# Three levels of later tiles, and another order of the final stage, in a mixer and mixture-of-experts kernel

### Which function is being tuned?

```python
scores = xt @ gate_w
ew, ei = jax.lax.top_k(scores, K)             # K = 2 of E = 8 experts
ew = jax.nn.softmax(ew, axis=-1)
wE = jnp.sum(ew[None] * (ei[None] == jnp.arange(E)[:, None, None]), axis=-1)
h = gelu(jnp.einsum('td,edf->etf', xt, w1) + b1[:, None, :])
o = jnp.einsum('etf,efd->etd', h, w2) + b2[:, None, :]
y = _layernorm(xt[None] + o, ln_g[:, None, :], ln_b[:, None, :])
out = jnp.einsum('et,etd->td', wE, y)
x = _layernorm(x + out)
```

### What was edited?

The later tiles are listed in three levels (up to groups 3, 5 and 7) and so counted a third time. The y rows of groups 4 and 5 are loaded when 14 batches are stored. In the final stage TensorE takes bias and weighed rows round by round; the payload of rounds 1 to 3 is added by VectorE where it weighs the second row. The transposes of the weights stand ahead of the last batch, the scale chain of round 2 beside that batch, and VectorE's and ScalarE's steps are put in another order.

```diff
-    LEVELS = (QUADS, GROUPS)
+    LEVELS = (QUADS, GROUPS - 2, GROUPS)
+    THIRD_ROUND_BATCHES = -(-(TOP * TOKENS * (GROUPS - 2) // GROUPS // P + E - 1) // BT)
...
+            rows_stored(THIRD_ROUND_BATCHES)
+            for g in range(QUADS, GROUPS - 2):
+                load_rows(g)
             rows_stored(BATCHES)
-            for g in range(QUADS, GROUPS):
+            for g in range(GROUPS - 2, GROUPS):
                 load_rows(g)
...
             def ranks(g):
+                if g == GROUPS - 2:
+                    count_rows(g)
+                    pe.wait_ge(counts_read, 2)
                 pe.wait_ge(chosen_ready, g + 1)
...
             def expert_batch(b, q, turn):
+                if isinstance(b, int) and b == BATCHES - 1:
+                    transpose_weights()
...
             def payload_and_bias(g):
                 h, q = g // QUADS, g % QUADS
-                mm(final[g][:].rearrange("p (j d) -> p j d", d=P), ident, pay[0][:, tiles_of(g), 0:P], start=True, stop=False)
+                if g < OT // TPG:
+                    mm(final[g][:].rearrange("p (j d) -> p j d", d=P), ident, pay[0][:, tiles_of(g), 0:P],
+                       start=True, stop=False)
                 mm(final[g][:], wET[:, h, :], lnb_sb[:, tiles_of(q), :].rearrange("k j d -> k (j d)"),
-                   start=False, stop=False)
+                   start=(g >= OT // TPG), stop=False)
...
-            for g in range(QUADS):
+            for r in range(3):
+                if r == 2:
+                    pe.wait_ge(z_ready, BATCHES * 2)
+                for g in (2 * r, 2 * r + 1):
+                    payload_and_bias(g)
+                for g in (2 * r, 2 * r + 1):
+                    weighed_rows(g)
+            for g in range(GROUPS - 2, GROUPS):
                 payload_and_bias(g)
-            for g in range(QUADS):
-                weighed_rows(g)
-            pe.wait_ge(z_ready, BATCHES * 2)
-            for g in range(QUADS, GROUPS):
-                payload_and_bias(g)
-            for g in range(QUADS, GROUPS):
+            for g in range(GROUPS - 2, GROUPS):
                 weighed_rows(g)
...
             weigh_first(1)
+            weigh_first(2)
             normalise_out(0)
+            weigh_first(3)
             normalise_out(1)
-            weigh_first(2)
-            weigh_first(3)
             normalise_out(2)
...
                 if g == QUADS + 1:
+                    read_counts(2)
                     alone(first_tiles)
-            read_counts(2)
+            read_counts(len(LEVELS))
...
+            third_round_scales = scales(1, 2, 1)
             for b in range(BATCHES):
-                expert_rows(b, b % NB, b // NB, first_half_scales if b >= FIRST_HALF_ROOTS else iter(()))
+                expert_rows(b, b % NB, b // NB, third_round_scales if b == BATCHES - 1 else
+                            first_half_scales if b >= FIRST_HALF_ROOTS else iter(()))
...
-                    ts(row, row, scale[:, t, 1:2], None, ALU.mult).then_inc(t1_ready, 1)
+                    stt(row, row, scale[:, t, 1:2], pay[0][:, t, 0:P], ALU.mult, ALU.add).then_inc(t1_ready, 1)
...
-            for r in (0, 2):
-                if r == 2:
-                    alone(scales(1, 2, 1))
-                    second_scales = scales(2, 3, 1)
-                    for _ in weigh_second(2):
-                        next(second_scales, None)
-                    alone(second_scales)
-                alone(weigh_second(r + 1))
-                alone(second_statistics(r))
-                beside = second_statistics(r + 1)
-                for _ in second_norm_scales(r):
-                    next(beside, None)
-                alone(beside)
-                alone(second_norm_scales(r + 1))
+            def together(one, other):
+                for _ in one:
+                    next(other, None)
+                alone(other)
+
+            alone(third_round_scales)
+            alone(weigh_second(1))
+            alone(second_statistics(0))
+            together(second_norm_scales(0), weigh_second(2))
+            alone(second_statistics(1))
+            together(scales(2, 3, 1), second_norm_scales(1))
+            alone(weigh_second(3))
+            alone(second_statistics(2))
+            together(second_norm_scales(2), second_statistics(3))
+            alone(second_norm_scales(3))
```

More of the change, by code:

```diff
@@ L577, in tokens, with count_rows @@
                 ins.then_inc(tokens_product, 1)
+            def count_rows(groups):
+                pe.wait_ge(dest_ready, TOP * groups)
+                mm(ps_rank[(groups - 1) // QUADS][:, COUNT0:COUNT0 + E], ones[:], seen[:], start=True, stop=True)\
+                    .then_inc(counts_ready, 1)
             def ranks(g):
+                if g == GROUPS - 2:
+                    count_rows(g)
+                    pe.wait_ge(counts_read, 2)
                 pe.wait_ge(chosen_ready, g + 1)
@@ L591, in ranks @@
                    start=False, stop=True).then_inc(ranks_ready, 1)
-            def count_rows(groups):
-                pe.wait_ge(dest_ready, TOP * groups)
-                mm(ps_rank[groups // QUADS - 1][:, COUNT0:COUNT0 + E], ones[:], seen[:], start=True, stop=True).then_inc(counts_ready, 1)
             pe.wait_ge(ident_ready, 1)
@@ L748, in up @@
                 elif b == 1 and h == 1:
-                    pe.wait_ge(counts_read, 2)
+                    pe.wait_ge(counts_read, len(LEVELS))
                 for s in range(2 * h, 2 * h + 2):
@@ L772, in down, with transpose_weights @@
                     ins.then_inc(down_product, 1)
+            def transpose_weights():
+                pe.wait_ge(wE_ready, 1)
+                pe.wait_ge(xbT_ready, BATCHES)
+                for h in range(HALF):
+                    ins = tr(ps_tx[1][:, block_of(h)], wE[:, 0, h * QUADS * TPG:(h + 1) * QUADS * TPG, :]
+                             .rearrange("p t e -> p (t e)"), ident)
+                ins.then_inc(wE_transposed, 1)
             def expert_batch(b, q, turn):
+                if isinstance(b, int) and b == BATCHES - 1:
+                    transpose_weights()
                 if isinstance(b, int) and b == EARLY_BATCHES:
@@ L798, in _ @@
             batches(pe, expert_batch)
[L800 to L805, removed]
             def rows_by_token(first, n, k):
@@ L1290, in read_counts @@
                 dve.wait_ge(counts_ready, n)
-                cp(rows_upto[:, (n - 1) * E:n * E], ps_rank[n - 1][0:1, COUNT0:COUNT0 + E]).then_inc(counts_read, 1)
+                cp(rows_upto[:, (n - 1) * E:n * E], ps_rank[(LEVELS[n - 1] - 1) // QUADS][0:1, COUNT0:COUNT0 + E]).then_inc(counts_read, 1)
             def link(instruction):
@@ L1341, in pad_rows @@
             def pad_rows():
-                dve.wait_ge(counts_read, 2)
+                dve.wait_ge(counts_read, len(LEVELS))
                 tt(pad_row[:], all_rows, bucket0[0:1, 0, :], ALU.add).then_inc(pad_rows_ready, 1)
```

### What did one profiled run look like?

The page is one execution under the profiler, slowest core; times in us unless marked ns, Lnnn a source line. Parts: engine busy times, 40 slices in busy tenths (PEclk is TensorE's granted clock), DMA queues, the critical chain, the costliest instruction groups (busy, mean ns, idle before and its releaser), DMA issues.

```text
span 257.8 us, 5463 instructions
## 1 busy us (share of the span) xinstructions
PE 213.7 (83%) x1316; PEld 165.4 (64%) x1317; DVE 168.9 (66%) x888; ACT 139.4 (54%) x412; POOL 147.3 (57%) x190
## 2 busy tenths in 40 slices
PE   3999989989889548479969999999949999995920
PEld 2467865767646426478858988988938984651710
DVE  1335545679834778772799877777744787378783
ACT  2243125665641305747746887887836839229433
POOL 8002930477777777777777777777777777100000
PEclk9999999999999875655979999999997999999795
DMA  5992000011111111644314444345593111544004
GB/s 160 253 329 69 0 0 1 14 59 45 60 56 51 53 53 52 158 111 133 91 58 114 115 107 123 94 106 133 177 346 93 52 53 55 174 178 164 0 0 164
DMA packets 22344, 26.13 MB, mean 101 GB/s; under 512 B 4262, under 2 KB 16441, under 8 KB 22316
## 3 DMA queue, kind: packets, MB, share of 16 engines
q1 hardware_dynamic: 17958, 16.84, 22.9%
q0 software_dynamic: 4320, 8.96, 10.4%
q10 hardware_dynamic: 38, 0.01, 0.0%
HBM read 14.15 MB, written 11.64 MB: 100 GB/s over the span
## 4 chain that ended last, share of the span: by engine, by line
PE 66%; DVE 18%; DMA 5%; ACT 4%; issue 3%; SPq 1%; POOL 0%; DVEq 0%; ACTq 0%
PE bank L769 13%; PE bank L753 11%; PE bank L576 3%; PE bank L503 3%; PE bank L819 3%; PE bank L827 3%; PE bank L546 3%; PE bank L483 3%; PE bank L553 3%; PE bank L736 3%; PE bank L484 3%; PE bank L762 3%; DMA gates_then_xb<-buckets 2%; PE bank L497 2%; DVE z1T L1194 2%
## 5 line engine op out<-in xcount | busy, mean ns | idle before, releaser
L1608 POOL DMA_INDIRECT buckets<-pay,dest x64 | 62.8, 981 | 32.6 <-issue 17.1
L1616 POOL DMA_INDIRECT y_rows<-powers_then_yb,row_ids x71 | 68.4, 963 | 21.7 <-issue 16.5
L753 PE MATMUL bank<-xbT,x_tok 128*128 128x128 f32 x288 | 43.2, 300 | 1.5 <-ACT xbT L966 0.9
L984 ACT ACTIVATE hidden<-bank,bcol 128x128 f32<-128x128 f32 x144 | 40.9, 371 | 6.5 <-PE bank L753 5.4
L769 PE MATMUL bank<-w_sb,hidden 128*128 x288 | 44.2, 299 | 0.0
L753 PEld LDWEIGHTS bank<-xbT,x_tok 128*128 128x128 f32 x288 | 40.0, 215 | 2.0 <-ACT xbT L966 1.3
L769 PEld LDWEIGHTS bank<-w_sb,hidden 128*128 128x128 f32 x288 | 37.0, 201 | 3.9 <-issue 0.4
L974 ACT ACTIVATE x_tok<-w_sb 128x256 f32 x72 | 26.3, 432 | 2.3 <-issue 2.3
L1453 DVE SCALAR_TENSOR_TENSOR powers_then_yb<-z1T,powers_then_yb,gbc 128x128 f32<-128x128 f32 x72 | 22.3, 349 | 5.1 <-DVE powers_then_yb L1448 0.3
L966 ACT ACTIVATE xbT<-bank 128x512 f32<-128x512 f32 x18 | 10.7, 597 | 22.6 <-PE bank L736 21.9
L1438 DVE TENSOR_TENSOR z1T<-bank,gates_then_xb 128x256 f32<-128x256 f32 x36 | 15.1, 419 | 11.2 <-PE bank L769 11.2
(11 more groups left out here) (193 smaller groups left out, 397.6 us busy)
## 6 DMA issues: line engine op xcount, KB each, us to landing
gates_then_xb<-buckets SPq DMA_DIRECT2D x72, 64.5 KB
by_token<-y_rows SPq DMA_DIRECT2D x8, 520.0 KB, 4.8
x_tok<-in_L_attn_x_dram SPq DMA_DIRECT2D x8, 256.0 KB, 5.8
out_dram<-out_rows SPq DMA_DIRECT2D x8, 256.0 KB, 2.5
y_rows<-powers_then_yb,row_ids POOLq DMA_INDIRECT x71
w_sb<-in_L_ffn_w_dram SPq DMA_DIRECT2D x1, 1024.0 KB
buckets<-pay,dest POOLq DMA_INDIRECT x64, 2.3
buckets<-pad SPq DMA_DIRECT2D x9, 64.5 KB, 2.7
```

The costliest lines, as they stand in the source:

```text
L753: ins = mm(ps_hid[(q % 2) * 2 + h][:, at:at + P], w1_now[q][:, s, c * P:(c + 1) * P], xbT[q % 2][:, s, :], start=True, stop=True)
L984: ins = f(hidden[q % 2][:, s, c, :], ps_hid[(q % 2) * 2 + s // 2][:, at:at + P], ACT.Gelu, bias=bcol[:, bass.ds(e[s] * FC + BIAS_ROW + c, 1)])
L1608: pool.indirect_dma_start(buckets, bass.IndirectOffsetOnAxis(ap=dest[:, k, t:t + 1], axis=0), pay[k][:, t, :], None).then_inc(scattered[g ...
L1616: pool.indirect_dma_start(y_rows, bass.IndirectOffsetOnAxis(ap=row_ids[q][:, s:s + 1], axis=0), yb[q][:, s, :], None).then_inc(yb_stored[q ...
```

### How fast was the old version?

| | us |
|---|---|
| median of 3 runs | 260.34 (260.24 to 260.91) |
| the profiled execution, its own time | 259.55 |
| its span | 257.8 |
| busy: TensorE, VectorE, ScalarE, GpSimd | 213.7, 168.9, 139.4, 147.3 |
| last expert product of TensorE ends | 212.9 |

### What happened to the run time?

The kernel now needs 3.0% less time.

The changed kernel takes 252.58 us (251.32 to 254.34, four runs) against 260.35 before: a ratio of 0.970, 95% interval 0.963 to 0.977. Its profiled execution took 251.7 us with a span of 250.0, where the one of before had 257.8.

A forecast was written before the change was run, and what follows sets the result against it. GpSimd's 71 serial row stores were taken to bound the kernel up to the last store, VectorE's serial tail the end. Minus 4.2, 2.7 and 3.0, plus 1.6 and 0.5, gave minus 7.8: 252.5 us, range 249.5 to 255.5.

The forecast's parts named there:

- The last store stays where it is, within 0.5 us: Expert loop: GpSimd's serial row stores set its pace, so the last store was expected to move by at most 0.5 us.
- the added count, read and table: In front of the stores: the added count, read and longer table, with 0.5 us put on the counts.
- VectorE and TensorE have slack there: In front of the last store: slack on both engines would keep the added work from moving that store beyond 0.5 us.
- The tail loses 4.2, 2.7 and 3.0 us and gains 1.6: VectorE's serial tail after its last expert tiles: four terms, minus 4.2, minus 2.7, minus 3.0 and plus 1.6 us.
- TensorE's list of two groups first: Final stage: with weight transposes moved ahead, round 0's norm chain starts near 221.0 instead of 225.21 us, minus 4.2.
- Round 2's scale chain in the last expert batch: Round 2's scale chain moves from the tail into the last expert batch, its rows loaded near 203 us: minus 2.7 us.
- Round 3's scale chain beside round 1's norm chain: Tail: round 3's scale chain runs beside round 1's norm chain, which ran alone for about 3 us: minus 3.0 us.
- The scalar_tensor_tensor in place of the multiplication: VectorE's second weighing: 0.31 us where the multiplication took 0.21, plus 1.6 us for the 16 tiles on the path.
- The last load lands near 226 us, before VectorE wants it: After the last store: the last load of y rows was estimated to land near 226 us, before VectorE wants it.
- The way to a slower kernel: Last expert batch: VectorE waits eight or nine us for groups 4 and 5, about 261.5 us; chance of slower 0.04.

### Why was the prediction right, and which of its steps missed?

The forecast was 252.5 us (249.5 to 255.5), and 252.58 was measured. The sum came out because two errors in it cancelled: the front cost 2.4 us more than forecast, and the tail, from VectorE's last expert tiles to the end, gained 2.4 us more. That the number is right to 0.1 us is luck.

**The main cause** is the new order of the final stage, with VectorE no longer waiting for TensorE in it and the early rows filling its time. From the last expert tiles to the end the kernel took 41.3 us before and 30.6 after. With TensorE's products put back into their old order, payload included, that stretch grew to 35.5 us and the time from 252.86 to 256.70. With the new final stage but without the third level it was 35.7 us, and the time 254.86. With the third level alone it was 41.0, and the time rose from 261.54 to 263.93. So the order wins by itself (5.6 us of that stretch), the early rows only with it; together they win 10.7 us there.

**"The last store stays where it is, within 0.5 us": the step that failed.** In the changed kernel's trace the last store came at 221.96 instead of 219.31 us, and the last expert tiles ended 2.9 us later. VectorE's longer table did grow, from 5.5 to 6.8 us, but the table isn't what sets the last store. The stores are one chain on GpSimd, from the first bucket store to the last y store, and its links hardly changed (171.1 us from the first start to the last before, 170.4 after); its start did. The first bucket store began at 51.59 instead of 48.21 us, 1.0 us of it by an earlier stage that the change doesn't touch and 2.4 by a longer gap behind the row numbers. The cause of the gap is the two memsets that the third level adds to GpSimd's setup: put into the kernel before by themselves, they lengthened it from 1.1 to 3.3 us, and the time rose by 1.9 us; with two fewer in the changed kernel it was 1.1 again. The forecast took the added count, read and table for the whole price, put 0.5 us on it, and had nothing for GpSimd's own program. How the 2.9 us divide stays open, though: with two memsets fewer the changed kernel took 252.08 us, no clear gain on 252.58 and 252.86, and its last expert tiles still ended at 219.17. There a second price showed, which "VectorE and TensorE have slack there" had denied: VectorE waited 4.06 us for the third count, the routed rows of group 6 came 4.2 us later than in the kernel before at nearly the same granted clock (0.66 and 0.67), and the stores, ahead by then, had to wait 2.20 us for them.

**"The tail loses 4.2, 2.7 and 3.0 us and gains 1.6": right in kind, too small in size.** The tail lost 10.7 us, not 8.3.

- TensorE's list of two groups first, forecast 4.2 us, was sized too small: VectorE's waits for TensorE's sums were 8.4 us before, and all went. The two in round 0 were 5.3 us, 4.5 and 0.9. The other 3.1, in the later rounds, had no term. With TensorE's old order and the payload put back together, 6.1 us of waits returned; which of the two brings how much no run separates. Round 0's norm chain starts 4.9 us after the last expert tiles instead of 8.7; by the clock that is 224.29 and not near 221, since the front moved, and since I had taken the last but one pair of expert tiles, at 214.00, for the last.
- Round 2's scale chain in the last expert batch, forecast 2.7 us: only 7 of its 13 steps fit beside the batch, and the other 6 run behind it from 219.34 to 220.47 us. About 1.6 us were won.
- Round 3's scale chain beside round 1's norm chain, forecast 3.0 us: the two together run from 230.19 to 233.57, 3.4 us, about as long as that norm chain alone before (3.2, from 230.34 to 233.57). So the overlap held, but not its worth. Round 3's scale chain hadn't stood alone before either: it ran beside round 2's weighing, 3.4 us together, and that weighing needs another place now, beside round 0's norm chain. Over these two norm chains, round 1's statistics, round 2's weighing and round 3's scale chain VectorE took 11.8 us before, 1.0 of it waits for TensorE that are counted above, and takes 9.3 now: 1.5 us won.
- The scalar_tensor_tensor in place of the multiplication, forecast at 0.10 us a tile: eight of them take 2.19 us and the eight multiplications took 1.66, so 0.07 a tile and 1.1 us for the 16 tiles on the path, not 1.6.

These are 8.4, 1.6 and 1.5 us won and 1.1 lost, 10.4 of the 10.7; the rest is spread over steps that run a little shorter.

**"The last load lands near 226 us, before VectorE wants it": right in substance, by 1 us.** The last loads were issued from 224.35 us on and landed 3.6 to 4.5 us later, near 229; the scale chain that reads them started at 230.19 without a wait. In the changed kernel with two memsets fewer the last store came 1.6 us later, and there that chain did wait, for 0.73 us.

**The way to a slower kernel**, VectorE stopped in the last batch by late rows of groups 4 and 5, didn't occur: those loads were issued at 205.15 us and first read at 215.78 without a wait.

The store's row in the profile ends before its data is in memory: the last one's ends at 222.97 us, and SyncE's loads, which wait for the rows to be stored, start at 224.35, 1.4 us later. The Trainium skill, in "Perfetto Trace Analysis", section "DMA Instruction — SWDGE (GPSIMD)", says of such stores that the profiler's end is that of the descriptors, not of the data; the trace agrees by those 1.4 us.

### What carries over to other kernels?

- Rows that come earlier are worth nothing until an engine asks for them earlier: look at what the reader does in the stretch, not only at when the data lands. Here the third level with its early rows cost 2.4 us by itself and, with the reader's order changed, was worth 2.0 to 2.3.
- In a tail of short serial chains on one engine, sum up its waits for the others first (8.4 us here). Moving work from the engine that is waited for to the one that waits can pay, even where it is slower there: together with the new order of TensorE's products it was worth 4.9 us of the tail.
- Where one engine issues a chain of stores from early on to the end, its first instruction is part of the critical path as long as nothing behind it holds the chain up: in seven of the eight traces here the last store came 170.3 to 171.5 us after the first. Compare the start of that chain in the two traces before looking for costs further on.

### What did the runs show of the hardware?

Two memsets of 0.09 us each in GpSimd's setup lengthened the gap ahead of its first indirect store by 2.2 us in the kernel before and by 2.4 in the changed one. The views of the DMA queues say what it stands behind. In narrow windows around that store each of the eight traces has one packet of an instruction queue. In the kernel before it is in 49.6 to 50.0 us (queue and kind: packets, MB, share):

```profile
q8 instruction: 1, 0.02, 20.3%
```

There the first store had gone out at 48.21, ahead of it, and the second followed at 50.08. With two memsets more the packet is in 49.6 to 50.0 as well,

```profile
q8 instruction: 1, 0.02, 14.8%
```

and the first store itself starts only behind it, at 50.44. In the changed kernel the packet is in 50.8 to 51.2 and the first store at 51.59; with four memsets it is in 50.0 to 50.4, with the first store ahead of it at 48.58 and the second behind it at 50.44. That the store waits for the code that this packet brings is argued from the order, which is the same in all of them; the profile doesn't name the wait ("issue"). The Trainium skill, in "Advanced Engine Details and Errata", section "ISA Cache", says that an engine other than TensorE holds its instructions in two lines of 16 KB, 256 instructions each. The trace agrees in the size (10 packets of this queue carry 0.16 MB); which instruction begins a line no run here shows.

The granted clock of the stretch from 95 to 135 us, in which the last groups are routed, differed from trace to trace: 0.67 of full speed (the levels are 1.2 and 2.4 GHz) in the trace of before, 0.79 and 0.77 in those of the changed kernel, 0.66 in that with four memsets. TensorE's longest wait for VectorE's routing in that stretch was 3.8 us in the kernel before and 7.5 to 7.6 in the changed one, behind the third count. The four runs of the changed kernel lay between 251.32 and 254.34 us; half a microsecond can't be told apart beside that.
